# Mixing queries with keys in fp32 on 32 rows per pair of heads, from tiles kept in SBUF, in place of six bf16 part products loaded from DRAM

## What was changed

The bf16 parts, their scratch in DRAM and their loads are gone. The first stage writes qa and ka of the own rows straight into SBUF tiles that live until the end. ka transposed is kept twice: once with the odd heads' rows zeroed, once with the even heads'. So a matmul over the 32 rows of a pair of heads gives the product of one head; four pairs lie in four row blocks of the array, and the order of the 16 products goes round the row blocks and the banks. The attention's sums of the own chunks are copied from PSUM into the SBUF tile of the mixing. The value columns in `val` stand 17 apart, in place of 32, and `acc` is cleared once. The next values are loaded in one transfer in the attention stage, the residual in one at the start of the mixing.

```diff
+VW = D + 1
...
-NS = 3
-QA_PARTS = (0, 1, 2, 0, 1, 0)
-KA_PARTS = (0, 0, 0, 1, 1, 2)
-SR = D * len(QA_PARTS)
+MROWS = 2 * D
+MBLOCKS = P // MROWS
...
-        self.qa_part = dram("qa_part_scratch", [NS, C, OWN], BF16)
-        self.ka_part = dram("ka_part_scratch", [NS, C, OWN], BF16)
-        self.qa = dram("qa_scratch", [CB, P, OWN], FP32)
-        self.ka = dram("ka_scratch", [T, C], FP32)
+        self.ka = dram("ka_scratch", [BEFORE, C], FP32)
         self.res = dram("res_scratch", [OWN, C], FP32)
-        self.y = dram("y_scratch", [NQ, P, T], FP32)
+        self.y = dram("y_scratch", [NQ, P, BEFORE], FP32)
...
+class OwnInputs:
+
+
+    def __init__(self, nc, ctx):
+        def sb(name, shape):
+            return ctx.enter_context(nc.sbuf_tensor(name, shape, FP32))
+
+        self.qa = sb("qa", [P, CB, OWN])
+        self.kat = [sb(f"kat{i}", [P, CB, OWN]) for i in range(2)]
+        self.ka = sb("ka_own", [P, OWN // P, C])
+        self.vnext = sb("vnext", [P, OWN // P, C])
+        self.yraw = sb("yraw", [P, NQ, OWN])
+        self.parity = sb("parity", [P, 2])
+        self.parity_made = ctx.enter_context(nc.semaphore("parity_made"))
+        self.vnext_loaded = ctx.enter_context(nc.semaphore("vnext_loaded"))
+
+    PARITY_STEPS = 1 + MBLOCKS + 1
...
-        qan = sb("qan", [P, CB, CH])
-        ka = sb("ka", [P, TPC, C])
+        ka = [sb(f"ka{i}", [P, TPC, C]) for i in range(OWN_CHUNK)]
+        ka += [mix.ka[:, TPC * f:TPC * (f + 1), :] for f in range(OWN_CHUNKS)]
         rgate = sb("rgate", [P, TPC, C])
-        apart = sb("apart", [P, 2, CB, NS, CH], BF16)
-        arest = [sb(f"arest{i}", [P, CB, CH]) for i in range(2)]
...
-                            nc.vector.scalar_tensor_tensor(out=qan[:, m, :], in0=bank[2 + m][:, :], scalar=-SCALE,
-                                                           in1=qan[:, m, :], op0=ALU.mult,
-                                                           op1=ALU.max).then_inc(qan_done, 1)
-
-
-                def rests(f):
-                    dve.wait_ge(ahi_done, START + f * 3 + 1)
-                    nc.vector.tensor_tensor(arest[0][:, :, :], qan[:, :, :], apart[:, 0, :, 0, :],
-                                            ALU.subtract).then_inc(arest_done, 1)
+                            qan = mix.qa[:, m, CH * f:CH * (f + 1)]
+                            nc.vector.scalar_tensor_tensor(out=qan, in0=bank[2 + m][:, :], scalar=-SCALE,
+                                                           in1=qan, op0=ALU.mult, op1=ALU.max).then_inc(qan_done, 1)
+
+
+                def odd_heads(f):
+                    dve.wait_ge(mix.parity_made, mix.PARITY_STEPS)
                     for m in range(CB):
-                        dve.wait_ge(ahi_done, START + f * 3 + m + 2)
-                        nc.vector.tensor_tensor(arest[1][:, m, :], bank[6 + m][:, :], apart[:, 1, m, 0, :],
-                                                ALU.subtract).then_inc(arest_done, 1)
+                        dve.wait_ge(katz_done[0], START + f * CB + m + 1)
+                        nc.vector.tensor_scalar(mix.kat[1][:, m, CH * f:CH * (f + 1)], bank[6 + m][:, :],
+                                                mix.parity[:, 1:2], None, ALU.mult).then_inc(katz_done[1], 1)
...
-                        if u == 0:
-                            dve.wait_ge(amid_done, START + f * 2 + 2)
-                            nc.vector.tensor_tensor(apart[:, 1, :, 2, :], arest[1][:, :, :], apart[:, 1, :, 1, :],
-                                                    ALU.subtract).then_inc(low_parts[1], 1)
...
-                    act.wait_ge(qan_done, START + f * 2 + 2)
-                    act.wait_ge(apart_stored, START + f * 64)
-                    nc.scalar.activation(apart[:, 0, :, 0, :], qan[:, :, :], ACT.Copy).then_inc(ahi_done, 1)
...
-                        nc.scalar.activation(apart[:, 1, m, 0, :], bank[6 + m][:, :], ACT.Copy).then_inc(ahi_done, 1)
+                        nc.scalar.activation(mix.kat[0][:, m, CH * f:CH * (f + 1)], bank[6 + m][:, :], ACT.Copy,
+                                             scale=mix.parity[:, 0:1]).then_inc(katz_done[0], 1)
...
-                        for i in range(2):
-                            act.wait_ge(arest_done, START + (c - OWN_CHUNK) * 3 + 2 * i + 1)
-                            nc.scalar.activation(apart[:, i, :, 1, :], arest[i][:, :, :],
-                                                 ACT.Copy).then_inc(amid_done, 1)
...
-                    nc.gpsimd.memset(val[:, :, :], 0.0).then_inc(consts, 1)
                     pool.wait_ge(zeroed, 1)
-                    pool.wait_ge(consts, 4)
...
+                def make_parity():
+                    steps = [0]
+
+                    def done(op):
+                        steps[0] += 1
+                        op.then_inc(mix.parity_made, 1)
+                        pool.wait_ge(mix.parity_made, steps[0])
+
+                    even, odd = mix.parity[:, 0:1], mix.parity[:, 1:2]
+                    done(nc.gpsimd.memset(mix.parity[:, :], 0.0))
+                    for r in range(MBLOCKS):
+                        done(nc.gpsimd.memset(mix.parity[MROWS * r:MROWS * r + D, 0:1], 1.0))
+                    done(nc.gpsimd.tensor_scalar(odd, even, -1.0, 1.0, ALU.mult, ALU.add))
...
-                for f in range(OWN_CHUNKS):
-                    pool.wait_ge(amid_done, START + f * 2 + 1)
-                    nc.gpsimd.tensor_tensor(apart[:, 0, :, 2, :], arest[0][:, :, :], apart[:, 0, :, 1, :],
-                                            ALU.subtract).then_inc(low_parts[0], 1)
...
-                        sp.wait_ge(qan_done, START + f * 2 + 2)
-                        sp.dma_start(scr.qa[:, :, own].rearrange("k p t -> p k t"), qan[:, :, :]
-                                     ).then_inc(qan_stored, 16)
-                        for i, dst in enumerate((scr.qa_part, scr.ka_part)):
-                            sp.wait_ge(low_parts[i], START + f + 1)
-                            for m in range(CB):
-                                sp.dma_start(dst[:, P * m:P * (m + 1), own].rearrange("s r t -> r s t"),
-                                             apart[:, i, m, :, :]).then_inc(apart_stored, 16)
...
-    def load(self, sp):
-        scr, W = self.scr, self.TILES * P
-        own = slice(self.first, self.first + W)
-        tokens = slice(BEFORE + self.first, BEFORE + self.first + W)
-        after = slice(tokens.start + 1, tokens.stop + 1)
-
-        def rows(dram, some):
-            return dram[some, :].rearrange("(i p) c -> p i c", p=P)
-
-        sp.dma_start(self.yraw[:, :, :], scr.y[:, :, tokens].rearrange("q p t -> p q t")).then_inc(self.y_loaded, 16)
-        for dst, parts, src in ((self.kst, KA_PARTS, scr.ka_part), (self.qst, QA_PARTS, scr.qa_part)):
-            for i, part in enumerate(parts):
-                sp.dma_start(dst[D * i:D * (i + 1), :, :], src[part, :, own].rearrange("(h d) t -> d h t", d=D)
-                             ).then_inc(self.loaded, 16)
-        sp.dma_start(self.vnext[:, :, :], rows(scr.xn, after)).then_inc(self.rest_loaded, 16)
-        sp.dma_start(self.qa[:, :, :], scr.qa[:, :, own].rearrange("k p t -> p k t")).then_inc(self.rest_loaded, 16)
-        sp.dma_start(self.ka[:, :, :], rows(scr.ka, tokens)).then_inc(self.rest_loaded, 16)
-        sp.dma_start(self.res[:, :, :], rows(scr.res, own)).then_inc(self.rest_loaded, 16)
...
-                    if g == NG - 3:
+                    if g == NQ * OWN_CHUNK + 2:
...
+                sp.dma_start(mix.vnext[:, :, :], scr.xn[BEFORE + 1:T + 1, :].rearrange("(i p) c -> p i c", p=P)
+                             ).then_inc(mix.vnext_loaded, 16)
                 sp.dma_start(w_proj[:, :, :], ap["w_proj"].rearrange("(k p) n -> p k n", p=P)).then_inc(w_loaded, 16)
-
-                for i in range(2):
-                    sp.wait_ge(y_stored[i], 16 * NQ * (OWN_CHUNK + 1) // 2)
-                ahead.load(sp)
...
-                c, n = cells[-1]
-                sp.wait_ge(acc_copied, START + NG)
-                sp.dma_start(scr.y[n, :, CH * c:CH * (c + 1)], yt[(NG - 1) % 2][:, :]).then_inc(start.y_last_stored, 16)
...
+                    if b == 0:
+                        pe.wait_ge(acc_cleared, 1)
...
-                        last = nc.tensor.matmul(acc[PAD * h:PAD * (h + 1), cut(c, j):CH],
-                                                val[:, j, PAD * (QH * n + h):PAD * (QH * n + h + 1)],
+                        last = nc.tensor.matmul(acc[PAD * h:PAD * h + VW, cut(c, j):CH],
+                                                val[:, j, VW * (QH * n + h):VW * (QH * n + h + 1)],
...
-                    act.wait_ge(y_stored[g % 2], g // 2 * 16)
-                    nc.scalar.activation(yt[g % 2][:, :], acc[:, :], ACT.Copy).then_inc(acc_copied, 1)
+                    c, n = cells[g]
+                    if c < OWN_CHUNK:
+                        act.wait_ge(y_stored[g % 2], g // 2 * 16)
+                        dst = yt[g % 2][:, :]
```

(118 more changed lines are left out.)

37 lines of the change are left out of this document (3 added, 34 removed).

## What the kernel has to compute

```python
# x: [4, 2048, 256], 16 heads of 16 channels; xn = layernorm(x); v = heads(xn)
q, k = split(xn @ W_attn)
y = softmax(causal(q @ k.T / 4)) @ v
e = v[1:] - y[:-1]
qa = -leaky_relu(-q[1:] / 4, 0.02)
ka = sigmoid(0.02 * (xn[:-1] @ W_k2) / 4)
y2 = tril(qa @ ka.T) @ e                   # linear attention: no softmax
out = x + (merge(y) + merge(y2)) @ W_proj + channel_mix(xn)
```

## Baseline

| | |
|---|---|
| time, median of 3 runs | 620.1 us (618.63 to 632.89) |
| the profiled execution's own time | 619.88 us |
| span of the profiled core (the slowest) | 618.2 us |
| spans of the eight cores | 606.3 to 618.2 us |
| busy: PE, VectorE (DVE), ScalarE (ACT), GpSimd (POOL) | 538.7, 466.0, 364.9, 59.7 us |
| moved by DMA | 46.69 MB in 52,101 packets |
| share of the chain that ended last: SyncE's DMA issues of L855 | 5% |

### One profiled run, no edit

How to read it: one execution, slowest core, us unless ns; L and a number is a source line. 1 busy time by engine, 2 the same in 40 slices (tenths; PEclk the granted TensorE clock), 3 DMA queues, 4 the chain that set the end, 5 groups by cost and what they waited for, 6 DMA issues and landing times. The chain is left out here.

```text
span 618.2 us, 10417 instructions; the slowest of 8 cores (606.3 to 618.2 us)
## 1 busy us (share of the span) xinstructions
PE 538.7 (87%) x3740; PEld 202.8 (33%) x3740; DVE 466.0 (75%) x1197; ACT 364.9 (59%) x426; POOL 59.7 (10%) x92
## 2 busy tenths in 40 slices
PE   0999968999999999999999999999999867857567
PEld 0657641222222222222222222222222223246555
DVE  3783849558999999999999999989999334145344
ACT  1465535445667766877776777868779754701011
POOL 6410112000101000101000000000000011011011
PEclk9999985557999999999999999999999997967779
DMA  8269960810034000016000000031000393099971
GB/s 242 98 187 181 304 200 15 95 28 18 35 50 73 18 19 2 17 31 91 2 19 2 17 2 18 2 90 66 1 19 1 70 206 100 18 131 180 180 146 47
DMA packets 52101, 46.69 MB, mean 76 GB/s; under 512 B 4881, under 2 KB 50194, under 8 KB 52050
## 3 DMA queue, kind: packets, MB, share of 16 engines
q1 hardware_dynamic: 49010, 40.26, 32.7%
q0 software_dynamic: 1200, 3.93, 1.7%
q10 hardware_dynamic: 1840, 1.84, 1.1%
HBM read 27.00 MB, written 18.88 MB: 74 GB/s over the span
## 5 line engine op out<-in xcount | busy, mean ns | idle before, releaser
L1332 ACT ACTIVATE prob<-score,expscale 128x1024 f32<-128x1024 f32 (+3 forms) x320 | 300.9, 985 | 128.0 <-PE score L1213 78.3
L1357 DVE TENSOR_REDUCE pmax<-slot 128x1 f32<-128x512 f32 x384 | 242.9, 684 | 13.8 <-PE slot L1180 12.1
L1180 PE MATMUL slot<-kst,qst 64*128 64x512 f16 (+3 forms) x640 | 191.3, 371 | 19.6 <-DVE pmax L1352 6.2
L1208 PE MATMUL score<-qst,kst 64*128 64x512 f16 (+3 forms) x640 | 157.5, 362 | 2.4 <-ACT prob L1332 1.8
L1227 PE MATMUL acc<-prob,val 128*32 128x512 f32 (+3 forms) x1280 | 156.3, 561 | 0.2 <-ACT yt L1316 0.2
L1352 DVE CUSTOM_DVE_ANT_0 sums<-slot,mask_qk 128x256 bf16<-128x256 f32 (+3 forms) x256 | 111.9, 486 | 19.0 <-PE slot L1180 17.3
L1180 PEld LDWEIGHTS slot<-kst,qst 64*128 64x128 f16 x640 | 47.4, 95 | 200.3 <-DVE pmax L1357 114.1
L1208 PEld LDWEIGHTS score<-qst,kst 64*128 64x128 f16 x640 | 36.3, 95 | 28.1 <-ACT prob L1332 13.9
L1303 POOL DMA_DIRECT2D y_scratch<-yt x15 | 8.3, 555 | 379.1 <-ACT yt L1316 379.1
L1633 ACT ACTIVATE y2t<-obank 128x512 f32<-128x512 f32 x8 | 4.8, 597 | 63.9 <-PE obank L1542 63.9
L1213 PE MATMUL score<-mask_kq,pick 128*128 128x128 f16 x256 | 38.8, 237 | 0.0
(11 more groups left out here) (151 smaller groups left out, 393.0 us busy)
## 6 DMA issues: line engine op xcount, KB each, us to landing
y_scratch<-yt POOLq DMA_DIRECT2D x15, 256.0 KB, 2.7
kst<-k_scratch SPq DMA_DIRECT2D x24, 128.0 KB, 4.9
qst<-q_scratch SPq DMA_DIRECT2D x24, 128.0 KB, 6.4
m_kst<-ka_part_scratch SPq DMA_DIRECT2D x24, 128.0 KB, 9.3
m_qst<-qa_part_scratch SPq DMA_DIRECT2D x24, 128.0 KB, 9.8
x_all<-x_in SPq DMA_DIRECT2D x4, 512.0 KB, 9.0
xn_scratch<-xn SPq DMA_DIRECT2D x4, 512.0 KB, 6.3
q_scratch<-part SPq DMA_DIRECT2D x8, 256.0 KB, 4.0
```

What stands on the lines that cost most here:

```text
L1180: last = nc.tensor.matmul(slot[w % SLOTS][:, at:at + wd], qst[c % BUFS][rows_of(h), column(n, h), P * i:P * (i + 1)], kst[seg][rows_of(h), ...
L1208: last = nc.tensor.matmul(score[half][:, e, 0:wd], keys, qst[c % BUFS][rows_of(h), column(n, h), t0:CH], start=True, stop=not diag)
L1332: nc.scalar.activation(prob[(2 * b + half) % (2 * PROBS)][:, :, 0:wd], score[half][:, :, 0:wd], ACT.Exp, scale=first.expscale[:, :]).then_ ...
L1357: last = nc.vector.tensor_reduce(dst, src, AX.X, ALU.max)
```

## Forecast, written ahead of the run

Transfers bound the mixing; without them PE's and VectorE's pace does. Tiles to 591.3 us, plus 4.5 for products and masks, 2 for low clock, less 2.5 in projection: span 595.3, plus 1.7 makes 597 us, range 588 to 609.

## On the chip

Change in run time: -5.3%.

The changed kernel takes 586.3 us in the median of 4 runs (581.96 to 590.51), against 619.7 us before: a ratio of 0.947 (95% interval 0.938 to 0.955).

The account below looks back on a forecast made before the run.

Parts of the forecast that it names:

- The mixing was bound by its transfers: Mixing, last 78 us: PE idles 21.0 us on parts' loads; without them PE's and VectorE's own pace ends the kernel.
- The sum for the mixing: Mixing: first products near 540.5 us, 544.3 after first rounds, seven tiles to 582.1, last tile to 591.3, plus allowances.
- 4.5 us for heavier products and later masks: Mixing: allowance of 0.6 us per tile for 128-column weights and masks starting only once all sixteen products are done.
- 2 us for the low clock: Mixing: allowance for products slowed from 1.06 to 1.89 us; kept small because the low clock came after waits now gone.
- The last tile: End of the mixing: put at 9.2 us, as from 608.99 to the span's end at 618.2 before the change.
- Four row blocks overlap: Mixing: a tile's 32 fp32 instructions cost no more than 1.06 us if row blocks overlap like the apply's column blocks.
- The projection gives 2.5 us: End of the projection, where PE is the limit: splits of the parts leave VectorE, ScalarE and stores, 2.5 us less.
- The attention between them should not move: Attention, between projection and mixing: no change in time, same products, 17 columns wide in the same blocks of 32 rows.
- The other side, value products of 17 columns that no longer overlap: Attention: 17-column value matmuls lose overlap with three neighbours, kernel above 700 us; slower by over 2% had chance 0.03.

## Afterwards

### Why the forecast of faster was right and its range missed

- **The mixing was bound by its transfers: right, and the main cause.** The forecast said that PE's and VectorE's own pace would end the kernel once the 21.0 us that PE stood idle on the parts' loads are gone. The mixing fell from 77.7 to 56.1 us on the slowest core (75.8 to 57.0 in the mean of eight), and PE's idle time on transfers of parts from 21.0 to 0. With 51 transfers of the same sizes put back and waited for, the mixing took 75.3 us again; with 34 of them put back and nobody waiting, 57.8 us. So 18 of the 19 us are the waits, with the slow clock that followed them: the granted clock of the mixing was 0.80 before and 0.96 after.
- **The sum for the mixing: right within 1.2 us, in part by luck, as two misses went opposite ways.** It ran from 540.5 to 597.8 us before the 2.5 us of the projection were taken off, 57.3 us for the 56.1 measured. The way from the first products to the second took 3.8 us, as in the sum, whose text has two rounds of products there where its number has one. Seven tiles were put at 44.3 us with their allowances (5.4 us each, 4.5 us for heavier products and later masks, 2 us for the low clock) and took 42.1. The last tile was put at 9.2 us and took 10.3; why it was longer is open.
- **Four row blocks overlap: right.** The sixteen fp32 products took 1.17 us, for 1.06 us in bf16. In the order that stays in a block, and in its PSUM bank, for four products they took 2.82 us and the mixing 12.4 us more (69.4 for 57.0), about half of it in its first two rounds, where the low clock also lasted 13.7 us for 3.4. The Trainium skill, page TensorEngine Tiling (Array Packing), section Theoretical Speedup, gives up to 4x for a small dimension of at most 32. Here the gain of going round the blocks was 2.82 / 1.17 = 2.4x.
- **The projection gives 2.5 us: right.** The attention's first product came at 88.4 us for 90.8 on the slowest core, and 2.5 us later again with the splits and their stores put back.
- **"The attention between them should not move": this is the step that failed.** The attention goes over 16 cells, whose sums are copied at the end of each. The forecast looked at the products and not at what the attention's last cell waits for. That cell lost 7.4 us on the slowest core (46.1 to 38.7) and 6.3 in the mean (44.6 to 38.3). SyncE had issued 17 transfers of the mixing's first pair ahead of a load that PE needs in that cell, and PE stood 9.02 us at it, for 3.17 after the change; behind the wait the clock was at 0.52, for 1.00. With 15 of these transfers put back, the cell took 45.4 us in the mean and the cores' mean span rose from 577.0 to 584.4 us. The median was then 591.9 us, inside the range. The wait was in the trace of before, as a wait of PE for `earlier_ka`; the transfers were counted only where they were used, in the mixing, and not where they were issued.
- **Cells 1 to 5: missed in the mean, cause open.** This is the same step of the forecast, that the attention does not move. In the profiled executions these cells took 4.4 us less in the mean, with 40.5 us at the low clock for 51.6. On the slowest core they took 3.8 us more, so they do not explain the profiled time. About 2 of the 4.4 us can be chance, as the profiled execution of the kernel before was the longest of eleven in the mean of the cores (611.6 us; the ten others 608.2). With 32-column values put back the profiled execution left them at 89.9 us, but the mean span over four executions rose by 4.7 us, some 3 of them in no other piece. So the narrower values are the likeliest cause, not a shown one. The splits put back left these cells at 89.9 us too, and their 3.2 us lie elsewhere. Both together were not tried.
- **The other side, value products of 17 columns that no longer overlap: did not come.** They were as fast as those of 32 columns (155.4 us busy for 156.3), and their narrower weights gave 0.8 us over ten cells.

Put together on the slowest core: -2.5 us ahead of the attention, +3.8 in cells 1 to 5, -1.2 in cells 6 to 15, -7.4 in the last cell and -22.1 from the last copy on make the 29.4 us by which the spans differ. The forecast had a span of 595.3 us and the profiled execution 588.8: -7.4 in the last cell, -1.2 in cells 6 to 15, +3.8 in cells 1 to 5, -1.2 in the mixing and -0.5 just ahead of it. That execution took 590.5 us, which is inside the range, and was the longest of four; the median of the four is 586.3.

### What to carry to other kernels

When loads are removed, look along the issuing queue at both ends: what waits for them, and what was issued behind them. An engine that waits for one late load, as PE did here, holds back everything behind it in its program, so a wait that belongs to side work can cost its full length. When small products are spread over row blocks, write them so that neighbours in the order sit in different blocks (and, as here, in different banks), and price them by the rows of a product that already does this over column blocks. And when the slowest of eight cores sets the time, a piece of 4 us in one profiled execution is weighed against the spans of all executions before it is given a cause.

### What the runs showed of the hardware

- Transfers that nobody waits for were nearly free: with 34 of them beside it (216 GB/s over 16 us) the mixing went from 57.0 to 57.8 us in the mean, by gaps of issue of 0.2 to 1.4 us and not by longer instructions.
- The limit of the mixing before was its transfers, and the trace does not part their issue from their moving. SyncE issued the 51 of them without a pause from 539.80 to 591.67 us, 1.02 us each, where the first took 0.36 us. Meanwhile the time that packets took was 1.15 of the 16 DMA engines' time (over 1, as packets overlap), at 169 GB/s. Rows of the kernel before:

```profile
539.80 0.36 SPq L852 DMA_DIRECT2D yraw<-y_scratch  x1
...
580.47 7.50 SPq L855 DMA_DIRECT2D m_qst<-qa_part_scratch  x6
...
590.73 0.94 SPq L860 DMA_DIRECT2D mres<-res_scratch  x1
```

```profile
540.00:596.00 56.00, 33.83 (x364) 28.33 (x364) 26.04 (x55) 4.52 (x9) 8.58 (x13) 0.77 1.15 169
```

- The Trainium skill, page DMA: Bandwidth & Descriptors, section Issuing engines are not separate DMA queues, calls the sequencer's time to initiate a transfer usually small beside the transfer. The trace agrees: 1.02 us of issue for each, and 9.3 and 9.8 us in the median from issue to landing for the slices of the two operands.
- The low clock after the projection starts at the same place in every core (87 to 93 us) and lasts between 24 and 75 us, with a spread of 27 to 72 us among the eight cores of one execution. It is at 0.50, that is 1.2 GHz. On the slowest core after the change it fell at 89.5 us, behind a gap of 2.92 us in PE's work, and stayed there while PE was busy in 59.4 of the 60 us from 100 to 160 us. What sets its length is open. Cells 1 to 5 took 84.5 to 100.4 us, the longer the longer the low clock lasted, and this does most to make one core the slowest: in the profiled execution after the change the slowest core spent 71.7 us there and the fastest 27.3.
